# Keeping the turned f16 halves of the context rows from the first attention layer for the second

### What does this kernel compute?

```python
x = x + tanh(g_xattn[0]) * L0_xattn(layernorm(x), ctx, ctx, Wq, bq, ... , use_causal_mask=1)
x = x + tanh(g_ffn[0])   * L0_moe(layernorm(x), ...)
x = x + tanh(g_xattn[1]) * L1_xattn(layernorm(x), ctx, ctx, Wq, bq, ...)
x = x + tanh(g_ffn[1])   * L1_moe(layernorm(x), ...)
# x and ctx: 16 sequences x 256 tokens x 256, f32; 16 heads of 16
# L0_xattn: q = x Wq + bq, k = ctx Wk + bk, v = ctx Wv + bv, soft causal mask, softmax, Wo
# L1_xattn: the same with rotary positions on q and k and a causal band of 128 keys
```

### Which lines change?

The first layer now stores `cT` of each sequence (both halves, 256 KB) to a DRAM tensor when both halves are there; ScalarE waits, before it writes `cT` again, until the store of the sequence before has landed. The second layer loads the halves straight into a `cT` of two buffers and has no `xin`, transposes, `upper` or `lower` of the context. Its loads come one iteration later in the program and wait for the V projection two sequences back. The maxima of the second layer are masked on VectorE in both kernels.

```diff
+    ctx_halves = nc.dram_tensor("ctx_halves", (B, P, 2 * KT * S), F16, kind="Internal").ap()
+    ctx_kept = sem("a_ctx_kept")
...
-        xin = sb("ctx_in", [P, 2, TT, D], F32)
+        if causal_band:
+            cT = sb("cT", [P, 2, 2, KT, S], F16)
+        else:
+            xin = sb("ctx_in", [P, 2, TT, D], F32)
+            cT = sb("cT", [P, 1, 2, KT, S], F16)
-        cT = sb("cT", [P, 2, KT, S], F16)
...   SyncE
                 def load(m):
-                    need(sp, "tc", m - 2)
-                    sp.dma_start(xin[:, m % 2, :, :], ctx_dram[m, :, :, :]).then_inc(ctx_in[m % 2], 16)
+                    if causal_band:
+                        need(sp, "vp", m - 2)
+                        sp.dma_start(cT[:, m % 2, :, :, :].rearrange("p a c s -> p (a c s)"), ctx_halves[m, :, :])\
+                          .then_inc(ctx_in[m % 2], 16)
+                    else:
+                        need(sp, "tc", m - 2)
+                        sp.dma_start(xin[:, m % 2, :, :], ctx_dram[m, :, :, :]).then_inc(ctx_in[m % 2], 16)
+
+                def keep(m):
+                    need(sp, "ch", m)
+                    need(sp, "cl", m)
+                    sp.dma_start(ctx_halves[m, :, :], cT[:, 0, :, :, :].rearrange("p a c s -> p (a c s)")).then_inc(ctx_kept, 16)
...
+                if causal_band:
+                    sp.wait_ge(ctx_kept, 16 * B)
...
-                    if 2 <= i + 5 < B:
-                        load(i + 5)
+                    if 2 <= i + 5 - L < B:
+                        load(i + 5 - L)
...
                     if i + 3 < B:
+                        if not causal_band:
+                            keep(i + 3)
                         need(sp, "qh", i + 3)
...   TensorE
-                                    project(t, 5, cT, wv, None, "vp")
+                                    project(t, 5, cT[:, (i + 2) * L % 2], wv, None, "vp")
...
-                            if x3:
-                                pe.wait_ge(ctx_in[(i + 3) % 2], 16 * (B // 2 * L + (i + 3) // 2 + 1))
+                            if x3 and not causal_band:
+                                pe.wait_ge(ctx_in[(i + 3) % 2], 16 * ((i + 3) // 2 + 1))
                                 need(pe, "vv", i + 2)
                                 input_transposes(i + 3, 5, xin, "tc")
...
                         if s == 6 and x3:
-                            need(pe, "ch", i + 3)
-                            need(pe, "cl", i + 3)
+                            if causal_band:
+                                pe.wait_ge(ctx_in[(i + 3) % 2], 16 * (B // 2 + (i + 3) // 2 + 1))
+                                need(pe, "vv", i + 2)
+                            else:
+                                need(pe, "ch", i + 3)
+                                need(pe, "cl", i + 3)
                             for t in range(TT):
-                                project(t, 5, cT, wk, bk, "kp")
+                                project(t, 5, cT[:, (i + 3) * L % 2], wk, bk, "kp")
...   ScalarE
-                        if s == 2 and x3:
+                        if s == 2 and x3 and not causal_band:
                             need(act, "tc", i + 3)
                             need(act, "vp", i + 2)
-                            upper(cT[:, 0], 5, "ch")
+                            if i + 3:
+                                act.wait_ge(ctx_kept, 16 * (i + 3))
+                            upper(cT[:, 0, 0], 5, "ch")
...   VectorE
-                        if s == 4 and x3:
+                        if s == 4 and x3 and not causal_band:
                             need(dve, "ch", i + 3)
-                            lower(cT[:, 1], 5, cT[:, 0], "cl")
+                            lower(cT[:, 0, 1], 5, cT[:, 0, 0], "cl")
```

### What does the profiler show before the change?

The page is one execution under the profiler, slowest core; times in us unless marked ns, Lnnn a source line. Parts: engine busy times, 40 slices in busy tenths (PEclk is TensorE's granted clock), DMA queues, the critical chain, the costliest instruction groups (busy, mean ns, idle before and its releaser), DMA issues. The chain is left out here.

```text
span 1887.0 us, 44916 instructions
## 1 busy us (share of the span) xinstructions
PE 1614.2 (86%) x16664; PEld 1234.7 (65%) x16664; DVE 1246.0 (66%) x3643; ACT 982.2 (52%) x1728; POOL 761.8 (40%) x932
## 2 busy tenths in 40 slices
PE   4689999767999999999996788888876898888884
PEld 3356666446888888888884455655643787777752
DVE  4678877735556565565556899889882566456646
ACT  4478877634444444444432465656544575555521
POOL 2255657865401001010034544423552445556643
PEclk9799999967999999999998799989897899999997
DMA  8853333214656535545233434322334366778633
GB/s 291 215 120 66 71 57 71 57 40 124 175 189 180 193 110 196 177 132 182 66 99 80 100 88 91 83 43 58 84 107 169 133 227 211 236 241 267 221 108 94
DMA packets 297706, 257.02 MB, mean 136 GB/s; under 512 B 198047, under 2 KB 270155, under 8 KB 296216
## 3 DMA queue, kind: packets, MB, share of 16 engines
q1 hardware_dynamic: 271256, 168.84, 33.1%
q0 software_dynamic: 26240, 85.32, 13.2%
HBM read 102.98 MB, written 107.74 MB: 112 GB/s over the span
## 5 line engine op out<-in xcount | busy, mean ns | idle before, releaser
L1641 PE MATMUL ps<-m_xT,m_w_halves 128*128 128x256 f16 x3360 | 413.7, 273 | 1.0 <-issue 1.0
L1641 PEld LDWEIGHTS ps<-m_xT,m_w_halves 128*128 128x128 f16 x3360 | 329.5, 98 | 40.0 <-issue 1.4
L1156 ACT ACTIVATE a_probs<-ps 128x1024 f32<-128x1024 f32 (+1 forms) x256 | 234.6, 917 | 167.4 <-PE ps L993 158.9
L1660 PE MATMUL ps<-m_w_halves,m_hiddenT 128*128 128x256 f16 x1680 | 229.6, 273 | 5.9 <-DVE m_hiddenT L1756 5.5
L1272 POOL TENSOR_TENSOR a_probs<-a_probs,a_half_above 128x512 f32<-128x512 f32 x128 | 162.0, 1268 | 155.2 <-ACT a_probs L1156 154.7
L1717 ACT ACTIVATE m_hiddenT<-m_hidden 128x256 f16<-128x256 f32 x280 | 116.6, 416 | 197.7 <-DVE m_hidden L1753 192.6
L993 PE MATMUL ps<-a_Q,a_K 32*128 32x256 f16 (+1 forms) x2048 | 146.0, 261 | 72.8 <-DVE a_neg_max L1354 34.8
L1756 DVE TENSOR_TENSOR m_hiddenT<-m_hidden,m_hiddenT 128x256 f16<-128x256 f32 x280 | 119.0, 425 | 135.0 <-ACT m_hiddenT L1717 131.2
L1608 POOL DMA_DIRECT2D expert_out<-m_y x40 | 28.9, 722 | 434.3 <-DVE m_y L1736 431.7
L1357 DVE TENSOR_REDUCE a_qT<-ps 128x4 f16<-128x1024 f32 x128 | 156.5, 1222 | 49.5 <-PE ps L1004 48.7
L993 PEld LDWEIGHTS ps<-a_Q,a_K 32*128 32x128 f16 x2048 | 82.3, 94 | 156.1 <-issue 69.0
(11 more groups left out here) (320 smaller groups left out, 3039.4 us busy)
## 6 DMA issues: line engine op xcount, KB each, us to landing
routed<-m_zeros POOLq DMA_DIRECT2D x32, 768.0 KB
r_space<-routed SPq DMA_DIRECT2D x48, 512.0 KB
routed_out<-m_y SPq DMA_DIRECT2D x48, 512.0 KB
r_w_load<-in_L_w SPq DMA_DIRECT2D x24, 896.0 KB
dispatched<-r_xT SPq DMA_DIRECT2D x10, 1024.0 KB, 6.4
expert_out<-m_y POOLq DMA_DIRECT2D x40, 256.0 KB
a_ctx_in<-in_ctx SPq DMA_DIRECT2D x32, 256.0 KB
m_experts_load<-in_L_experts SPq DMA_DIRECT2D x18, 384.0 KB, 3.5
```

The lines of the kernel that those rows point to most:

```text
L1156: A(pr[:, g % 2, 2 * jp:2 * jp + 2, :], SC[:, :, 0:SPAN], ACT.Exp, scale=1.0 / math.sqrt(DH)).then_inc(asem["ex"], 1)
L1641: last = mm(psum[:, v % HB, m * CH:(m + 1) * CH], wh[:, u, ws_, m, d_ * F0 + f_ * P:d_ * F0 + (f_ + 1) * P], xT[:, q % XB, xs_ * KT + d_, ...
L1660: last = mm(psum[:, 4 + 2 * (q % 2) + t, 0:D], hT[:, hs_, f_, t * P:(t + 1) * P], wh[:, u, ws_, 2, f_ * D:(f_ + 1) * D], start=f_ == 0 and ...
```

### How fast was the old version?

| | value |
|---|---|
| time, median of 3 runs | 1890.79 us (1890.26 to 1891.69) |
| time of the profiled execution | 1888.9 us, its span 1887.0 us |
| first attention layer, iterations | about 29 to 390 us |
| second attention layer, context projections | 1019.5 to 1368.9 us |
| 1100 to 1150 us (second layer) | PE 44.54, DVE 46.94, ACT 30.50, POOL 22.58 us busy; PEclk 1.00; DMA share 0.40 |
| 1150 to 1200 us | PE 42.20, DVE 44.54, ACT 31.53, POOL 24.10; PEclk 1.00; DMA 0.37 |
| 1200 to 1250 us | PE 46.99, DVE 40.81, ACT 30.62, POOL 17.99; PEclk 0.97; DMA 0.39 |
| 1250 to 1300 us | PE 43.36, DVE 45.12, ACT 30.39, POOL 14.96; PEclk 0.93; DMA 0.27 |
| 0 to 50 us (opening of the first layer) | PE 20.39, DVE 20.99, ACT 20.51; DMA 0.90, 286 GB/s |
| 50 to 340 us (first layer) | PE 255.88, DVE 234.05, ACT 205.22; PEclk 0.96; DMA 0.47, 99 GB/s |

### Did it help?

New time over old: 1.0032, so close to no change.

The changed kernel took 1896.8 us (median of 42 runs) against 1891.13 us for the kernel before (42 runs): a ratio of 1.0032, 95% interval 1.002 to 1.0044. It is slower by about 6 us, where 9 us faster was forecast.

What follows compares the result with a forecast made beforehand. The prediction took VectorE as the tighter of two engines taking turns with TensorE in the second attention layer. From 1890.8 us it took 11 off and added 2 for the stores: 1882 us, 8 times in 10 between 1874 and 1888.

Steps and rivals of the forecast that it cites:

- does between two rows of maxima is on the path in most iterations: Second attention layer: removing VectorE's context subtraction of 0.68 us from the maxima's row for 16 sequences saves 11 us.
- the steps of heavy projection take back: Second layer: slack in the heavy projection steps removes about as much as the transposes' 3 us.
- The allowance for the transposes: Second layer, step 2: removed TensorE transposes count in some iterations, a third of 16 x 0.6, up to 3 us.
- The price of the stores: First layer: 16 stores of 256 KB hide in the steady part but not quite in the opening, adding 2 us.
- The wait that the prediction described: First layer's opening: ScalarE's second copy into cT waits for the first store, pushing the first maxima by 1 to 2 us.
- the way in which the prediction let the time end slower: First layer's stores delay transposing DMAs about 1 us each every iteration, second layer gives back half of 11 us: about 1902 us.

### Why was the prediction wrong?

**What makes the changed kernel slower.** In the second layer VectorE adds gathered expert rows from step 0 of each of the first iterations on, and waits for a gather that GpSimd issued only one step earlier. The change took nine TensorE instructions out of every iteration, and with that a 16 KB load of TensorE's code moved to about 1 us behind the issue of that gather. The gather then took 3.9 to 4.3 us from issue to add instead of 2.8 to 3.4 us, TensorE idled behind VectorE, and its granted clock fell from 1.00 to 0.91: the iterations of sequences 5 to 8 took 94.3 us instead of 89.5 us, with less work. Moving only the code loads, by 64 unused TensorE instructions ahead of the layer, brought them to 90.1 us and the kernel from a ratio of 1.0032 (1.002 to 1.0044) to 1.0007 (0.9993 to 1.002), some 4.7 of the 6 us. Those intervals just touch, but the stage agrees, a shift by 112 instructions gave 88.6 us at clock 1.00, and giving the instructions back as unused transposes gave 88.8 us and a ratio of 0.9996 (0.9979 to 1.0012). That is the larger part of the measured loss; the prediction had no term for it. With the loads out of the way the ratio is 1, not the gain that was forecast, for the two reasons that follow: the removed work was hardly on the path, and the opening of the layer gave back what there was.

**The step that failed: what VectorE "does between two rows of maxima is on the path in most iterations", 16 x 0.68 = 11 us.** The rows it rested on were right (a subtraction of 0.679 us per sequence, VectorE busy 41 to 47 us of 50), and the inference was not. (Iterations of the second layer are named here by the sequence whose maxima VectorE takes in them, and have eight steps. Nine kernels were profiled: four turn the context in the second layer, five load the halves.) The subtraction stood before the maxima of step 5, and TensorE, busy without a gap with the Q projection and the scores of that step, had those no sooner: in iteration 10 the time from the maxima of step 4 to those of step 5 was 2.39 us with the subtraction and 2.40 us without it. VectorE's wait at this one place, the first maxima of step 5, summed over iterations 1 to 14, was 1.4 to 2.2 us in the four kernels that turn the context in the second layer and 8.0 to 11.5 us in the five that load the halves, which are 8.8 us of subtractions lighter there. (Where TensorE ran at the lower clock, this wait is longer than what was saved.) The waits of VectorE between 1060 and 1250 us (us in total, times, longest) say the same of the whole row. The kernel before:

```profile
DVE a_masked_scores L1354 <- PE ps L1004: 10.1, 16, 1.4
DVE x_res L783 <- DMA r_space<-expert_out,gather_row: 7.2, 7, 1.7
```

The changed kernel with its code loads moved by 64 instructions:

```profile
DVE a_masked_scores L1379 <- PE ps L1023: 17.8, 22, 1.5
DVE x_res L785 <- DMA r_space<-expert_out,gather_row: 6.3, 6, 1.8
```

The wait for the gathers is a second place that holds VectorE in these iterations, 7.2 us before, and the prediction has no term for it. What the subtraction was worth is read where the same stretches repeat best from kernel to kernel. In iterations 6 to 8, at clock 1.00, the kernel before with only the stores added took 66.0 us and the changed kernel with its code moved by 112 instructions 65.9 us: nothing. In iterations 10 to 12, which gather nothing, every kernel that turns the context took 69.9 us, the changed kernel with four unused transposes put back per sequence 69.4 us: three subtractions of 0.68 us and three ScalarE copies were worth 0.5 us together. The prediction knew of slack that "the steps of heavy projection take back" and put it at 3 us; it took nearly the whole term of 11.

**Given back in the opening.** The first maxima of the second layer came 1.8 us sooner behind its first TensorE instruction, in four of the five kernels that load the halves. By the next iteration this was lost: iteration 1 began 47.3 us behind that instruction before and 47.4 us after, since VectorE, early, waited 4.8 us instead of 0.9 us for the gathers of sequences 4 to 6. The five iterations from the first maxima were longer in every kernel that loads the halves: 109.5 to 114.7 us in five kernels, against 103.0 to 105.8 us in the three kernels that turn the context themselves and have no shifted code. TensorE ran there at a lower clock, 0.76 to 0.81 in iteration 1 in all five, against 0.89 to 0.95 in the four kernels that turn the context. With its gathers issued earlier in both, the changed kernel was 5.8 us slower in these five iterations, more than it gained in the other ten. Why the clock rises later there isn't settled. Fewer transposes alone do not explain it, since with them back these iterations still took 111.2 us; the traffic that loads the halves was never tested alone.

**The allowance for the transposes, 3 us, less as much for slack,** came out at nothing in the sum. In sequences 5 to 8 the transposes count for nothing: with four unused ones per sequence put back, these took 88.8 us, and without them, the code moved by 112 instructions, 88.6 us. In iterations 10 to 12 they count for more than the subtraction that the prediction held to be the gain: 69.4 us with them and 68.3 or 68.4 us without, 0.35 us per sequence of the 0.6 us allowed.

**The price of the stores, 2 us, is borne out as far as it could be measured.** With the store alone the kernel took 1886.53 us against 1885.47 us, ratio 1.0011 (0.9995 to 1.0027). The wait that the prediction described is there: ScalarE's second copy into the halves' buffer waits for the store before it and starts at 48.18 us instead of 41.71, and the scores of the first maxima follow at 52.73 us instead of 49.81.

```profile
48.18 0.60 ACT L1183 ACTIVATE a_cT<-ps 128x512 f16<-128x512 f32 x1 [6.30 <-DMA ctx_halves<-a_cT]
...
52.73 0.61 PE L1023 MATMUL ps<-a_K,a_Q 32*128 32x256 f16 x4
```

VectorE's first maxima came only 0.5 us later (54.90 against 54.37 us). From there the first layer took 319.1 us against 317.0, but two other kernels without a store took 318.9 and 320.3 us, so that single executions do not settle this price. The second iteration of the changed kernel has a gap at a transposing DMA: a store is issued behind the clearing writes, the transposing DMAs behind it take longer to issue (4.84 and 6.06 us, 4.08 and 5.55 before), those of the next scores go out at 80.89 us (78.53 before), and TensorE stands 3.35 us for them.

```profile
67.76 1.05 SPq L946 DMA_DIRECT2D dispatched<-r_xT  x2
68.91 0.86 SPq L892 DMA_DIRECT2D ctx_halves<-a_cT  x1
69.90 4.84 SPq L898 DMA_TRANSPOSE a_Q<-a_qT  x2
74.78 6.06 SPq L898 DMA_TRANSPOSE a_K<-a_kT  x4
80.89 2.54 SPq L916 DMA_TRANSPOSE a_Q<-a_qT  x2
...
84.61 0.39 PE L1012 MATMUL ps<-a_Q,a_K 32*128 32x256 f16 x2 [3.35 <-DMA a_Q<-a_qT]
```

That this gap is the stores' doing is not shown: this iteration took 24.3 us against 19.1 before, but 23.9 us also in the kernel before with only the gathers of its second layer moved, which has no store. The fourth, fifth and sixth iterations of the first layer took 19.3, 18.8 and 19.8 us, against 19.2, 18.8 and 19.8 before: the stores did hide there. So the way in which the prediction let the time end slower, transposing DMAs delayed by the stores in every iteration, did not happen; the loss came from a DMA of another kind, at another place.

**What the change is worth.** With the gathers issued one step earlier, the changed kernel took 0.9952 (0.993 to 0.9973) of the time before, and the kernel before with that edit alone 0.9944 (0.9928 to 0.9959). The 9 to 11 us that could be had were in the wait for the gather, not in turning the context, and the change has no measurable gain of its own.

### What carries over to other kernels?

Before work taken from a busy engine is counted as time, look in the same stretch for what that engine waits for next behind that work, and whether the other engine has a gap there. Here the next thing was scores that TensorE made without a gap, and a subtraction of 0.68 us came back as 0.60 us of waiting. A wait for a DMA issued a fixed step earlier takes a saving back too, and one line that issues it earlier was worth 9 to 11 us here, with or without the change. In a long unrolled program, the removal of a few instructions per iteration also moves the code loads against everything else; before a surprise is put down to the change itself, shift the code by some dozens of unused instructions outside the loop and compare stage by stage. Place such filler with care and price it in the trace.

### What did the runs show of the hardware?

- A 16 KB code load of TensorE (0.9 to 1.3 us in these iterations) that started about 1 us after a gather was issued went with a landing about 1 us later. The edge is not sharp: of the loads that started 0.4 to 0.7 us behind a gather in iteration 5, two went with 4.1 and 4.4 us from issue to add and three with 3.3 or 3.4 us. Two such loads come per 512 TensorE instructions, 139 in the whole program.
- A semaphore increment on TensorE is not free: 112 in a row took the gap between the layers from 6.2 to 16.0 us, 192 took it to 28.8 us, about 0.15 us each (28.8/192, 16.0/112). 32 matmuls of two columns left it at 6.2 us.
- A wait of some 2 us per iteration went with TensorE's granted clock falling to 1.2 GHz for a part of each: PEclk 0.91 with the longer wait, 0.98 to 1.00 with the shorter one or none.
